# Allocating the small tables first, then a filler, so that the buffers TensorE reads begin at multiples of 512 bytes

## The chip, the core and the metric

The kernel runs on one core of one Trainium2 chip. The metric is the device time of one execution in microseconds (us), and lower is better. The time before is 1228.06 us, the median of three runs.

## The reference, cut to what matters

One transformer layer with layer norms behind both halves. The first half is causal attention in windows of 64 tokens, each window seeing itself and the one before it. The second half is a feed-forward block with eight experts that share their large weights and differ by low-rank terms of rank 16.

```python
x = x_in                                   # (4, 1024, 256)
q, k, v = x @ Wq, x @ Wk, x @ Wv           # 16 query heads, 4 key heads of 128
scores  = q·[k_prev, k] / sqrt(128), masked
out     = softmax(scores) @ [v_prev, v]
x = layernorm(x + out @ Wo)

logits = x @ gate_w.T                      # 8 experts, the best 2 are taken
w = softmax(top2(logits), axis=sequence)
for e in range(8):
    h = silu(x @ w_up.T + 2 * x @ up_A[e].T @ up_B[e].T) * (x @ w_gate.T + 2 * x @ gate_A[e].T @ gate_B[e].T)
    mixed += c[e] * h
    lora  += 2 * (c[e] * h) @ down_A[e].T @ down_B[e].T
x = layernorm(x + mixed @ w_down.T + lora)
```

## The kernel before, in words

All products that need more accuracy than one pass gives are made from parts: every operand is held as a high part and a low part (`HI`, `LO`, type float32r, four bytes a value). The helper `product` (line 76) then issues three matmuls for each chunk of 128 rows: (HI, HI), (HI, LO), (LO, HI), where the first names the part of the stationary operand, which is loaded into the array by a weight load of 128x128, and the second the part of the moving operand, which streams through it. Line 83 is the matmul in it, and nearly all matmuls of the profile carry that line. Transposes (lines 93, 414, 486, 520, 1159) and the scores (line 475) are plain float32 matmuls with 128 moving columns.

**First half** (`attention_phase`). The 4096 tokens run in 16 groups of 256. A loop over the groups holds, on TensorE and for each of four key heads `g`: the transposes of the probabilities (line 486), the scores of the next head (line 475), the query projection two heads ahead (`project_q`, 24 matmuls with 256 moving columns; stationary `wq_sb` in `split_area`, moving `attn_xt`), the head's output (`head_out`, 12 of 256 columns; stationary `attn_v_sb`, moving `turned`) and the output projection of the head before (`project_out`, 24 of 256 columns; stationary `attn_o_sb`, moving `attn_wo_sb`). Once a group come the key projection (`project_k`, 24 like those of the queries), the value projection (`project_v`, 12 of 512 columns; stationary `attn_xt`, moving `wv_sb` in `split_area`) and the transposes of the input and of the group before.

**Second half** (`expert_phase`). The tokens run in 8 groups of 512, two in a loop's turn: `p = 0` reads the turned tokens from `turned`, `p = 1` from `ffn_x1t`. Everything else in the two groups is written by the same code. For each of six blocks `j` of hidden columns, TensorE makes the base products (6 matmuls of 512 columns from the turned tokens, stationary in `split_area`, and 3 from `ffn_z_first`, stationary `up_b_sb` or `gt_b_sb`, for each of up and gate), then the low-rank product down (moving `ffn_parts`, 512 columns), the product down (`down`, 12 matmuls of 256 columns; stationary `ffn_parts`, moving `down_sb` in `split_area`) and the difference between the two experts (moving `ffn_z_delta`).

The order of the work is written out by hand on every engine, with semaphores between engines. Buffers lie in each partition in the order in which the program asks for them, one after the other from byte 16512 on, each rounded up to 32 bytes. The buffers named `attn_...` and `ffn_...` are taken and given back by the two halves, and begin behind the ones that `build` holds throughout (`keep`, `raw`, `split_area`, `up_b_sb`, `gt_b_sb`). The views that are cut from `split_area` all begin at a multiple of 512 bytes from its start, and so do all HI and LO parts, chunks and heads within a buffer, so that the place of a buffer's start beyond a multiple of 512 bytes holds for each of its float32r operands.

Of the kernel before, what the change touches and what calls it, by code (L numbers as in the profile page):

```python
# [16 lines left out]
F32R = mybir.dt.float32r  # L17
BF16 = mybir.dt.bfloat16
# [4 lines left out]
P = 128  # L23
D = 256
DC = D // P
B, T = 4, 1024
HEADS, KV, HD, WIN = 16, 4, 128, 64
GT2 = 512
TT2 = GT2 // P
REP = HEADS // KV  # L30
GT = 256
GW = GT // WIN
NG = B * T // GT
TT = GT // P
NT = B * T // P
E, R, HID = 8, 16, 704
# [5 lines left out]
ER = E * R  # L42
# [3 lines left out]
RAW = max(DC * (HEADS + 2 * KV) * HD, sum(a * b for a, b in FFN_SHAPES))  # L46
SCALE = float(HD) ** -0.5
NEG = -1e30
BIG = 3e38
EPS = 1e-5  # L50
HI, LO = 0, 1
# [111 lines left out]
def select(dve, keep, step, k, first_tile, end_tile):  # L163
# [6 lines left out]
    def routed(instruction):  # L170
        step[0] += 1
        instruction.then_inc(keep.route, 1)
        dve.wait_ge(keep.route, step[0])
# [7 lines left out]
    if k == 1:  # L181
        routed(dve.scalar_tensor_tensor(out=every, in0=chosen[:, 0, tiles, :], scalar=-BIG, in1=every,
                                        op0=ALU.mult, op1=ALU.add))
# [11 lines left out]
def attention_phase(nc, sem, raw, split_area, experts, x, wq, wk, wv, wo, gate_wt, ffn_loads, x1_dram, keep):  # L195
# [4 lines left out]
    ident, ffn_loaded = keep.ident, keep.ffn_loaded  # L200
    top, mask_tok = keep.top, keep.mask_tok
    with ExitStack() as ctx:
        def local(name, shape, dt=F32):
            return ctx.enter_context(nc.sbuf_tensor("attn_" + name, shape, dt))
# [6 lines left out]
        wq_sb, wk_sb, wv_sb = (split_area[:, a:b].rearrange("p (a c n) -> p a c n", a=2, c=DC)  # L211
                               for a, b in ((0, n_q), (n_q, n_q + n_k), (n_q + n_k, n_q + 2 * n_k)))
        wo_sb = local("wo_sb", [P, 2, HEADS, D], F32R)
        gate_sb = local("gate_sb", [P, DC, E])

        x_in = local("x_in", [P, TT, D])
        x_res = local("x_res", [P, TT, D])
# [2 lines left out]
        v_sb = local("v_sb", [P, GW, 2, KV * HD], F32R)  # L220
        q_sb = local("q_sb", [P, GW, REP, WIN])
        neg_s = local("neg_s", [P, 2 * GW, P])
        neg_max = local("neg_max", [P, 2 * GW])
        row_sum = local("row_sum", [P, 2 * GW])
        spare = local("spare", [P, 2 * KV + 1])
        row_inv = local("row_inv", [P, 2 * GW])
        prob = local("prob", [P, 2 * GW, P])
        pt_sb = keep.turned[:, :, :].rearrange("p a (w n) -> p a w n", w=GW)
        x1t_first = keep.turned[:, :, :].rearrange("p a (c n) -> p a c n", c=DC)
        o_sb = local("o_sb", [P, 2, 2, TT, REP, P], F32R)  # L230
        summed = local("summed", [P, TT, D])
        stats = local("stats", [P, TT, 6])
        mean_var = local("mean_var", [P, TT, 2])
        var_eps = local("var_eps", [P, TT])
        minus_half = keep.minus_half
        rstd = local("rstd", [P, TT])
        x1_cur = keep.x1_cur
        x1t = local("x1t", [P, DC, GT])
        mask = local("mask", [P, P])
        mask_first = local("mask_first", [P, P])  # L240
        mask_table = local("mask_table", [P, NG, WIN])
        logits, order = keep.logits, keep.order

        qp = keep.banks[0:2]
# [38 lines left out]
        with nc.Block() as block:  # L283
# [51 lines left out]
            def _(pool):  # L335
                def then_wait(instruction, count):

                    instruction.then_inc(filled, 1)
                    pool.wait_ge(filled, count)
# [9 lines left out]
                for half in range(2):  # L349
# [3 lines left out]
                    then_wait(pool.affine_select(  # L353
                        out=mask[rows, 0:WIN], in_=mask[rows, 0:WIN], compare_op=ALU.is_gt, fill=NEG, base=0,
                        pattern=[[1, WIN]], channel_multiplier=-1), n)
                    for m in (mask, mask_first):
                        n += 1
                        then_wait(pool.affine_select(
                            out=m[rows, WIN:P], in_=m[rows, WIN:P], compare_op=ALU.is_ge, fill=NEG, base=0,
                            pattern=[[-1, WIN]], channel_multiplier=1), n)  # L360
                    table = mask_table[rows, :, :]
                    n += 1
                    then_wait(pool.affine_select(
                        out=table, in_=table, compare_op=ALU.is_gt, fill=NEG, base=0,
                        pattern=[[0, NG], [1, WIN]], channel_multiplier=-1), n)

                first = mask_table[:, :, :].rearrange("p (b g) k -> p b g k", b=B)[:, :, 0, :]
                pool.memset(first, NEG).then_inc(masks_ready, 1)
                pool.wait_ge(masks_ready, 1)
# [363 lines left out]
            def _(dve):  # L733
# [14 lines left out]
                def maxes(i, g):  # L748
                    s = 4 * i + g
                    for b in range(2):  # L750
# [5 lines left out]
                        for t in range(4):  # L756
# [3 lines left out]
                                out=neg_s[:, n, :], in0=sp[b][:, t * P:(t + 1) * P], in1=m[:, :], scale=-SCALE,  # L760
                                scalar=BIG, op0=ALU.add, op1=ALU.min, accum_out=neg_max[:, n:n + 1])
                        last.then_inc(max_done, 1)
# [172 lines left out]
def expert_phase(nc, sem, raw, experts, x1_dram, out, keep):  # L935
# [7 lines left out]
    with ExitStack() as ctx:  # L943
        def local(name, shape, dt=F32):
            return ctx.enter_context(nc.sbuf_tensor("ffn_" + name, shape, dt))
# [7 lines left out]
        ident, x1_in, x1_loaded, top, mask_tok = keep.ident, keep.x1_in, keep.x1_loaded, keep.top, keep.mask_tok  # L953
        minus_half, ident_bf, ones = keep.minus_half, keep.ident_bf, keep.ones
# [8 lines left out]
        y_masked = local("y_masked", [P, 2, GT2])  # L963
        y_parts = local("y_parts", [P, 2, GT2], F32R)
        summed = local("summed", [P, TT2, D])
        stats = local("stats", [P, TT2, 6])
        mean_var = local("mean_var", [P, TT2, 2])
        var_eps = local("var_eps", [P, TT2])
        rstd = local("rstd", [P, TT2])
        spare = local("spare", [P, 1])  # L970
        mask_wide = local("mask_wide", [P, 2, TT2, ER], BF16)
        c_wide = local("c_wide", [P, 2, TT2, P])

        tile_max = local("tile_max", [P, 2 * B])
        seq_max = local("seq_max", [2 * B, 1])
        diag = local("diag", [2 * B, 2 * B])
# [608 lines left out]
def build(nc, x, wq, wk, wv, wo, gate_wt, w_up, w_gate, w_down, up_a, up_b, gate_a, gate_b, down_a, down_b, out):  # L1585

    x1_dram = nc.dram_tensor("x1_dram", [B * T, D], F32, kind="Internal").ap()
    with ExitStack() as ctx:  # L1590
        def sem(name):
            return ctx.enter_context(nc.semaphore(name))

        def sbuf(name, shape, dt=F32):
            return ctx.enter_context(nc.sbuf_tensor(name, shape, dt))

        keep = Named()
        keep.ident, keep.ident_bf, keep.ones = sbuf("ident", [P, P]), sbuf("ident_bf", [P, P], BF16), sbuf("ones", [P, P])
        keep.minus_half = sbuf("minus_half", [P, TT2])  # L1600
        keep.x1_cur = sbuf("x1_cur", [P, TT, D])
        keep.x1_in = sbuf("x1_in", [P, TT2, D])
        keep.turned = sbuf("turned", [P, 2, DC * GT2], F32R)

        keep.logits, keep.same = sbuf("logits", [P, NT * E]), sbuf("same", [P, NT, E])
        keep.chosen = sbuf("chosen", [P, 2, NT, E])
        keep.order, keep.key = sbuf("order", [P, E]), sbuf("key", [P, NT])
        keep.top = sbuf("top", [P, 2, NT])
        keep.mask_tok = sbuf("mask_tok", [P, 2, NT, E], BF16)
        keep.banks = [ctx.enter_context(nc.psum_tensor(f"bank{k}", [P, 512], F32)) for k in range(8)]  # L1610
        keep.ffn_loaded, keep.x1_loaded, keep.x1_stored = sem("ffn_loaded"), sem("x1_loaded2"), sem("x1_stored")
        keep.route, keep.order_ready = sem("route"), sem("order_ready")
        keep.pad_zero = sem("pad_zero")
        keep.x1t_done, keep.x1t_hi, keep.x1t_lo = sem("x1t_done2"), sem("x1t_hi"), sem("x1t_lo")
        keep.z_done, keep.mask_wide_ready, keep.mask_done = sem("z_done"), sem("mask_wide_ready"), sem("mask_done")

        raw = sbuf("raw", [P, RAW])
        split_area = sbuf("split_area", [P, 2 * DC * (HEADS + 2 * KV) * HD], F32R)
        experts = expert_weights(raw, split_area, sbuf("up_b_sb", [P, 2, HPAD], F32R), sbuf("gt_b_sb", [P, 2, HPAD], F32R))  # L1620

        def by_rows(w):
            return w.rearrange("(c p) n -> p c n", p=P)

        r_up, r_gate, r_up_a, r_gate_a, r_up_b, r_gate_b, r_down_a, r_down_b, r_down = experts.raw
        ffn_loads = [
            (r_up, by_rows(w_up)), (r_gate, by_rows(w_gate)), (r_up_a, by_rows(up_a)), (r_gate_a, by_rows(gate_a)),
            (r_up_b[:, 0, :], up_b), (r_gate_b[:, 0, :], gate_b), (r_down_b[:, 0, :], down_b),
        ]

        for r_, w_ in ((r_down_a, down_a), (r_down, w_down)):
            ffn_loads += [(r_[:, 0:HC - 1, :], by_rows(w_[0:WHOLE, :])), (r_[0:HLAST, HC - 1, :], w_[WHOLE:, :]),
                          (r_[HLAST:P, HC - 1, :], w_[WHOLE:, :])]
        attention_phase(nc, sem, raw, split_area, experts, x, wq, wk, wv, wo, gate_wt, ffn_loads, x1_dram, keep)
        expert_phase(nc, sem, raw, experts, x1_dram, out, keep)

# [28 lines left out]
```

## Time and profile before

| | us |
|---|---|
| median of 3 runs | 1228.06 |
| lowest and highest of them | 1225.56, 1229.24 |
| the profiled execution's own time | 1225.99 |
| its span, first to last instruction | 1224.2 |
| TensorE (PE) busy in the span | 1188.4 (97%) |
| weight loads (PEld) busy | 1105.5 (90%) |
| VectorE (DVE) busy | 892.6 (73%) |
| ScalarE (ACT) busy | 664.9 (54%) |
| GpSimd (POOL) busy | 86.9 (7%) |

1.8 us lie outside the span. Matmuls overlap their neighbours, so the length that a row prints for one matmul is not what it costs; the distance from the start of one run of matmuls to the start of the next, divided by their number, is. That distance is called the pace here.

### The profile page before, as it was taken

How to read it: one execution, taken by the hardware profiler on the slowest of the kernel's cores; microseconds unless marked ns; L12 is line 12 of the kernel's file. 1: busy time of each engine (PE TensorE's matmuls, PEld its weight loads, DVE VectorE, ACT ScalarE, POOL GpSimd, SP SyncE). 2: the span in 40 equal slices, each digit the busy share in tenths (PEclk: the TensorE clock that was granted, in tenths of full speed). 3: DMA queues.
4: the chain of work that ended last, by engine and by line, in shares of the span. 5: the costliest groups of instructions: out<-in, count | busy, mean ns of one | idle time of the engine just before them, and what ended most of it. 6: DMA issues, size and time to landing. Idle time of an engine off the chain costs nothing. (4 is left out here: it accounts for less than half of the span.)

```text
span 1224.2 us, 24842 instructions
## 1 busy us (share of the span) xinstructions
PE 1188.4 (97%) x8517; PEld 1105.5 (90%) x8517; DVE 892.6 (73%) x2638; ACT 664.9 (54%) x1857; POOL 86.9 (7%) x111
## 2 busy tenths in 40 slices
PE   7999999999999999999999998799999999999996
PEld 6999999999999999999999998588888888888884
DVE  5686676676676676676666886778878787888876
ACT  5765665665665665655655665444444444444432
POOL 3000000000000000000000000210111111010000
PEclk9999999999999999999999999899999999999998
DMA  5140000000000000000000001100101011010000
GB/s 172 36 132 18 26 2 23 26 0 26 26 0 26 26 0 26 26 0 26 26 0 26 17 1 44 35 18 18 35 18 35 18 41 46 17 34 18 18 18 35
DMA packets 32954, 34.69 MB, mean 28 GB/s; under 512 B 1808, under 2 KB 30608, under 8 KB 32912
## 3 DMA queue, kind: packets, MB, share of 16 engines
q1 hardware_dynamic: 32912, 34.16, 8.6%
q8 instruction: 23, 0.38, 0.1%
q14 instruction: 19, 0.16, 0.0%
HBM read 25.76 MB, written 8.39 MB: 28 GB/s over the span
## 5 line engine op out<-in xcount | busy, mean ns | idle before, releaser
L615 ACT ACTIVATE attn_prob<-attn_neg_s,attn_neg_max 128x128 f32<-128x128 f32 x512 | 198.8, 390 | 117.3 <-DVE attn_neg_max L759 117.3
L83 PE MATMUL bank<-attn_xt,split_area 128*128 128x256 f32 x1920 | 244.7, 283 | 4.8 <-DVE split_area L735 3.2
L83 PEld LDWEIGHTS bank<-attn_xt,split_area 128*128 128x128 f32 x1920 | 231.9, 189 | 5.5 <-issue 5.5
L83 PE MATMUL bank<-attn_wo_sb,attn_o_sb 128*128 128x256 f32 x1536 | 194.7, 282 | 0.0
L83 PEld LDWEIGHTS bank<-attn_wo_sb,attn_o_sb 128*128 128x128 f32 x1536 | 184.6, 188 | 0.1
L1345 ACT ACTIVATE ffn_parts<-raw 128x512 fp32r<-128x512 f32 (+1 forms) x144 | 91.1, 633 | 150.1 <-DVE raw L1431 145.2
L735 DVE TENSOR_TENSOR turned<-bank,turned 128x512 fp32r<-128x512 f32 x130 | 83.7, 686 | 109.0 <-ACT turned L601 105.7
L601 ACT ACTIVATE turned<-bank 128x512 fp32r<-128x512 f32 x128 | 69.8, 594 | 139.4 <-PE bank L486 139.3
L475 PE MATMUL bank<-attn_kt,attn_q_sb 128*128 128x128 f32 x1024 | 126.2, 277 | 0.7 <-ACT attn_q_sb L623 0.7
L475 PEld LDWEIGHTS bank<-attn_kt,attn_q_sb 128*128 128x128 f32 x1024 | 120.7, 194 | 1.0 <-ACT attn_q_sb L623 0.9
L1393 DVE TENSOR_TENSOR ffn_parts<-raw,ffn_parts 128x512 fp32r<-128x512 f32 (+1 forms) x144 | 100.3, 698 | 20.8 <-ACT ffn_parts L1345 19.2
L1423 DVE TENSOR_TENSOR raw<-raw,bank 128x512 f32<-128x512 f32 (+1 forms) x96 | 65.5, 683 | 56.3 <-ACT raw L1335 56.3
L1335 ACT ACTIVATE raw<-bank 128x512 f32<-128x512 f32 (+1 forms) x96 | 57.3, 597 | 87.5 <-PE bank L83 67.3
L83 PE MATMUL bank<-turned,attn_v_sb 128*128 128x256 f32 x768 | 100.7, 280 | 0.8 <-DVE turned L735 0.8
L615 ACT ACTIVATION_READ_ACCUMULATOR attn_prob<-attn_neg_s,attn_neg_max 128x1 f32 x512 | 96.2, 188 | 0.0
L83 PEld LDWEIGHTS bank<-turned,attn_v_sb 128*128 128x128 f32 x768 | 94.4, 188 | 1.1 <-DVE turned L735 1.1
L768 DVE RECIPROCAL attn_row_inv<-attn_row_sum 128x4 f32<-128x4 f32 x128 | 22.7, 177 | 98.7 <-ACT attn_prob L615 98.7
L771 DVE TENSOR_TENSOR attn_prob<-attn_prob,attn_row_inv 128x512 f32<-128x512 f32 x128 | 88.7, 693 | 4.4
L759 DVE CUSTOM_DVE_ANT_0 attn_neg_s<-bank,attn_mask 128x128 f32<-128x128 f32 x384 | 86.5, 286 | 0.3 <-issue 0.3
L735 DVE TENSOR_TENSOR attn_o_sb<-bank,attn_o_sb 128x512 fp32r<-128x512 f32 x128 | 82.4, 686 | 3.2
L83 PE MATMUL bank<-turned,split_area 128*128 128x512 f32 x312 | 82.6, 401 | 0.5 <-PEq L283 0.5
L83 PE MATMUL bank<-ffn_x1t,split_area 128*128 128x512 f32 x312 | 79.5, 390 | 0.0
(160 smaller groups left out, 1822.9 us busy)
## 6 DMA issues: line engine op xcount, KB each, us to landing
attn_x_in<-x SPq DMA_DIRECT2D x16, 256.0 KB, 2.8
attn_x_res<-x SPq DMA_DIRECT2D x16, 256.0 KB, 2.9
x_dram<-x_cur SPq DMA_DIRECT2D x16, 256.0 KB, 2.2
x_in<-x_dram SPq DMA_DIRECT2D x8, 512.0 KB, 4.1
ffn_x_res<-x_dram SPq DMA_DIRECT2D x8, 512.0 KB, 3.9
out<-ffn_summed SPq DMA_DIRECT2D x7, 512.0 KB, 3.2
raw<-wq SPq DMA_DIRECT2D x4, 512.0 KB, 8.2
raw<-wo SPq DMA_DIRECT2D x4, 512.0 KB, 3.4
```

The costliest lines, as they stand in the source:

```text
L83: last = eng.matmul(out, stationary(a, c), moving(b, c), start=start and m == 0, stop=stop and m == n - 1, skip_group_check=True)
L475: last = pe.matmul(sp[b][:, t * P:(t + 1) * P], q_sb[:, w, 2 * pair:2 * pair + 2, :], kt[:, g, w * WIN:w * WIN + 2 * WIN], start=True, sto ...
L601: act.activation(pt_sb[:, HI, 2 * b:2 * b + 2, :].rearrange("p w n -> p (w n)"), po[b][:, :], ACT.Copy).then_inc(pt_hi, 1)
L615: last = act.activation(out, src, ACT.Exp, bias=neg_max[:, n:n + 1], scale=-1.0, accum_out=row_sum[:, n:n + 1])
L735: return dve.tensor_tensor(out, src, hi.bitcast(F32), ALU.subtract)
L759: last = dve.tensor_tensor_reduce(out=neg_s[:, n, :], in0=sp[b][:, t * P:(t + 1) * P], in1=m[:, :], scale=-SCALE, scalar=BIG, op0=ALU.add, ...
L768: dve.reciprocal(row_inv[:, 4 * b:4 * b + 4], row_sum[:, 4 * b:4 * b + 4]).then_inc(inv_done, 1)
L771: dve.tensor_tensor(tiles, tiles, row_inv[:, 4 * b:4 * b + 4].unsqueeze(2).to_broadcast([P, 4, P]), ALU.mult).then_inc(prob_ready, 1)
L1335: act.activation(gated[rows_of(j), k, :], sums(j)[0], ACT.Silu).then_inc(silu_done, 1)
L1345: act.activation(parts[rows, j % 2, k, HI, :], gated[rows, k, :] if k < 2 else mixed_sb[rows, 0, :], ACT.Copy).then_inc(part_hi, 1)
L1393: return dve.tensor_tensor(out_, src, hi.bitcast(F32), ALU.subtract)
L1423: dve.tensor_tensor(gated[rows, k, :], gated[rows, k, :], sums(j)[1], ALU.mult).then_inc(gate_done, 1)
```

## The change

No instruction is added, taken away or moved: the sequences on all five engines are the same, apart from line numbers that shift by one or two. What changes is where buffers lie. The routing tables, `ident_bf` and `minus_half` are allocated first, then a filler `lead` of 48 floats that nobody reads, and the large buffers behind it; in each half the small statistics are moved behind the large buffers.

```diff
+LEAD = 48
...
-        gate_sb = local("gate_sb", [P, DC, E])
...
-        neg_max = local("neg_max", [P, 2 * GW])
-        row_sum = local("row_sum", [P, 2 * GW])
-        spare = local("spare", [P, 2 * KV + 1])
-        row_inv = local("row_inv", [P, 2 * GW])
...
-        stats = local("stats", [P, TT, 6])
-        mean_var = local("mean_var", [P, TT, 2])
-        var_eps = local("var_eps", [P, TT])
...
-        rstd = local("rstd", [P, TT])
...
         mask_table = local("mask_table", [P, NG, WIN])
+        neg_max = local("neg_max", [P, 2 * GW])
+        row_sum = local("row_sum", [P, 2 * GW])
...
+        rstd = local("rstd", [P, TT])
+        gate_sb = local("gate_sb", [P, DC, E])
...
+        mask_wide = local("mask_wide", [P, 2, TT2, ER], BF16)
+        c_wide = local("c_wide", [P, 2, TT2, P])
+
         stats = local("stats", [P, TT2, 6])
...
-        keep.ident, keep.ident_bf, keep.ones = sbuf("ident", [P, P]), sbuf("ident_bf", [P, P], BF16), sbuf("ones", [P, P])
-        keep.minus_half = sbuf("minus_half", [P, TT2])
-        keep.x1_cur = sbuf("x1_cur", [P, TT, D])
-        keep.x1_in = sbuf("x1_in", [P, TT2, D])
-        keep.turned = sbuf("turned", [P, 2, DC * GT2], F32R)
...
+        keep.ident_bf, keep.minus_half = sbuf("ident_bf", [P, P], BF16), sbuf("minus_half", [P, TT2])
+        sbuf("lead", [P, LEAD])
+        keep.ident, keep.ones = sbuf("ident", [P, P]), sbuf("ones", [P, P])
+        keep.x1_cur = sbuf("x1_cur", [P, TT, D])
+        keep.x1_in = sbuf("x1_in", [P, TT2, D])
+        keep.turned = sbuf("turned", [P, 2, DC * GT2], F32R)
```

The start of each buffer that a matmul or a transpose reads, in bytes beyond a multiple of 512 (worked out from the order and the sizes):

| buffer | before | after |
|---|---|---|
| `split_area` (all large weights), `up_b_sb`, `gt_b_sb`, `attn_wo_sb` | 320 | 0 |
| `ffn_x1t`, `ffn_z_first`, `ffn_z_delta`, `ffn_parts`, `ffn_y_parts` | 320 | 0 |
| `attn_xt`, `attn_v_sb`, `attn_q_sb`, `attn_kt`, `attn_x_in` | 384 | 0 |
| `turned`, `x1_cur`, `x1_in` | 416 | 0 |
| `attn_o_sb`, `attn_prob`, `ffn_c_wide`, `ffn_mask_wide` | 32 | 0 |
| `attn_x1t` | 192 | 0 |
| `ident` | 128 | 0 |
| `ident_bf` | 128 | 32 |
| `attn_gate_sb` | 320 | 320 |

A window of keys in `attn_kt` begins at a multiple of 256 bytes from that buffer's start, before and after.

## Rows read from the trace of the kernel before

**Rows 1.** The page: busy time by engine, and the granted clock in 40 slices.

```profile
PE 1188.4 (97%) x8517; PEld 1105.5 (90%) x8517; DVE 892.6 (73%) x2638; ACT 664.9 (54%) x1857; POOL 86.9 (7%) x111
...
PEclk9999999999999999999999999899999999999998
```

**Rows 2.** Windows, PE alone: stretch, length, PE busy (instructions), granted clock, DMA share, GB/s.

```profile
122.40:734.00 611.60, 611.60 (x5146) 1.00 0.05 16
734.00:826.00 92.00, 81.71 (x489) 0.96 0.10 32
826.00:1224.00 398.00, 384.20 (x2010) 0.99 0.09 27
```

**Rows 3.** Timeline of PE, an attention group: start, length, engine, line, operation, out<-in, count.

```profile
602.63 3.07 PE L83 MATMUL bank<-attn_xt,split_area 128*128 128x256 f32 x24
605.54 1.57 PE L83 MATMUL bank<-turned,attn_v_sb 128*128 128x256 f32 x12
606.94 3.00 PE L83 MATMUL bank<-attn_xt,split_area 128*128 128x256 f32 x24
609.78 0.60 PE L520 MATMUL bank<-ident,x_cur 128*128 128x128 f32 x4
610.13 3.05 PE L83 MATMUL bank<-attn_wo_sb,attn_o_sb 128*128 128x256 f32 x24
613.02 1.04 PE L486 MATMUL bank<-ident,attn_prob 128*128 128x128 f32 x8
...
615.60 2.97 PE L83 MATMUL bank<-attn_xt,split_area 128*128 128x256 f32 x24
618.41 1.58 PE L83 MATMUL bank<-turned,attn_v_sb 128*128 128x256 f32 x12
619.82 2.95 PE L83 MATMUL bank<-split_area,attn_xt 128*128 128x512 f32 x12
622.61 0.95 PE L528 MATMUL bank<-attn_gate_sb,attn_x1t 128*128 128x8 f32 x8
...
633.21 2.99 PE L83 MATMUL bank<-attn_wo_sb,attn_o_sb 128*128 128x256 f32 x24
636.05 1.03 PE L486 MATMUL bank<-ident,attn_prob 128*128 128x128 f32 x8
```

**Rows 4.** Timeline of PE, second half: runs of the group p = 0, then p = 1.

```profile
1028.08 1.57 PE L83 MATMUL bank<-turned,split_area 128*128 128x512 f32 x6
1029.49 0.86 PE L83 MATMUL bank<-ffn_z_first,up_b_sb 128*128 128x512 f32 x3
1030.19 1.56 PE L83 MATMUL bank<-turned,split_area 128*128 128x512 f32 x6
...
1035.03 1.59 PE L83 MATMUL bank<-split_area,ffn_parts 128*128 128x256 f32 x12
1036.46 0.86 PE L83 MATMUL bank<-ffn_z_delta,up_b_sb 128*128 128x512 f32 x3
...
1046.20 1.52 PE L83 MATMUL bank<-ffn_x1t,split_area 128*128 128x512 f32 x6
1047.56 0.84 PE L83 MATMUL bank<-ffn_z_first,up_b_sb 128*128 128x512 f32 x3
1048.24 1.52 PE L83 MATMUL bank<-ffn_x1t,split_area 128*128 128x512 f32 x6
...
1051.42 0.28 PE L1038 MATMUL bank<-split_area,ffn_parts 128*128 128x256 f32 x1
...
1052.14 0.86 PE L83 MATMUL bank<-ffn_z_delta,up_b_sb 128*128 128x512 f32 x3
```

**Rows 5.** Groups by line, PE: line, operation, out<-in, shape, count | busy, mean ns | idle before.

```profile
L83 PE MATMUL bank<-turned,split_area 128*128 128x512 f32 x312 | 82.6, 401 | 0.5 <-PEq L283 0.5
...
L83 PE MATMUL bank<-split_area,ffn_parts 128*128 128x256 f32 x480 | 63.8, 283 | 0.0
...
L83 PE MATMUL bank<-ffn_z_first,up_b_sb 128*128 128x512 f32 x144 | 41.0, 393 | 1.7 <-DVE ffn_z_first L1393 1.7
```

More of the change, by code:

```diff
@@ L241, in attention_phase @@
         mask_table = local("mask_table", [P, NG, WIN])
+        neg_max = local("neg_max", [P, 2 * GW])
+        row_sum = local("row_sum", [P, 2 * GW])
+        spare = local("spare", [P, 2 * KV + 1])
+        row_inv = local("row_inv", [P, 2 * GW])
+        stats = local("stats", [P, TT, 6])
+        mean_var = local("mean_var", [P, TT, 2])
+        var_eps = local("var_eps", [P, TT])
+        rstd = local("rstd", [P, TT])
+        gate_sb = local("gate_sb", [P, DC, E])
         logits, order = keep.logits, keep.order
@@ L970, in expert_phase @@
         spare = local("spare", [P, 1])
-        mask_wide = local("mask_wide", [P, 2, TT2, ER], BF16)
-        c_wide = local("c_wide", [P, 2, TT2, P])
         tile_max = local("tile_max", [P, 2 * B])
```

## The prediction

> **What bounds the kernel now.** I read the page first. TensorE is busy for 1188.4 us of the 1224.2 us span, and the next engine, DVE, for 892.6 us; the granted clock stands at 9 (90% or more) in nearly every slice [rows 1]. The table by stretches says where that is complete: from 122.4 to 734.0 us, which is attention, PE has no idle time at all, at a granted clock of 1.00, the upper level of 2.4 GHz. In the second half it is busy for 384.2 of 398.0 us [rows 2]. So the time of attention is the sum of the paces of its matmuls and nothing else, and an edit which leaves every instruction in place can only act through those paces. Waits, DMA and the other engines need no further look: they are covered by PE as long as PE is not made much faster.
>
> The next view is the timeline of PE, from which paces follow as (next run's start minus this run's start) / count. A run behind float32 transposes or scores begins with one longer gap: the query run at 602.63 takes 605.54 - 602.63 = 2.91 us for 24 matmuls, the key run at 606.94, which has no float32 ahead, 2.84 us or 118.3 ns each, so the longer gap is about 2.91 - 23 x 0.118 = 0.20 us [rows 3].
>
> **Does the place of a buffer matter at all?** The trace has a control for this. The groups p = 0 and p = 1 of the second half run the same code from different buffers. Six matmuls from `turned` (416 bytes beyond a multiple of 512, against 320 for their weights) take 1029.49 - 1028.08 = 1.41 us, the same six from `ffn_x1t` (320 against 320) 1047.56 - 1046.20 = 1.36 us, that is 235 and 226.7 ns each. The three `ffn_z_first` behind them take 0.70 us against 0.68 us [rows 4]. So the place can matter, by some 3%.
>
> What about it matters isn't said by one pair, so I set the paces beside the table of starts. Two kinds:
>
> - 512 columns: equal starts of the two operands (320 and 320) give 226.7 ns; unequal ones give 235 (`turned`) and, for the value projection with 320 against 384, (622.61 - 619.82) / 12 = 232.5 ns [rows 3, 4].
> - 256 columns: equal starts (`down`, 320 and 320) settle at 120 ns: six matmuls from 1051.42 to 1052.14, one row standing for six alike [rows 4]. Unequal ones are quicker: keys 118.3; head output (606.94 - 605.54) / 12 = 117; output projection (636.05 - 633.21) / 12 / 2 = 118.3; and one query run in each group, that at 615.60, with 2.81 us, (2.81 - 0.20) / 23 = 113.5 ns, the quickest of all, with the same starts as the slower query runs [rows 3].
>
> So with equal starts a matmul takes about what its columns need at 2.4 GHz plus the time of 32 columns: 256 + 32 = 288 columns are 120.0 ns, 512 + 32 = 544 are 226.7 ns. Long matmuls gain by equal starts, short ones lose. After the change every such pair has equal starts, at 0. My forecast takes the two classes that have equal starts today as the model for all.
>
> **The change part by part.** No instruction is added, removed or moved, and no wait. The moved statistics and tables are read and written by DVE, ACT and POOL, which have the cover of a gapless PE; I cost them at nothing, and a loss of a few ns each there would stay under DVE's 73%. Transposes and scores, float32 with 128 columns, run the same way against stationary tiles at 32, 384 or 416; I leave them at nothing too. `attn_kt`, whose windows begin at multiples of 256 bytes in any case, belongs here.
>
> Attention, one group of 256 tokens, if each pace goes to 120 and 226.7 ns:
> - Query runs, four. At 120 ns one takes 0.20 + 23 x 0.120 = 2.96 us. Three stand at 2.91 (+0.05 each), one at 2.81 (+0.15): +0.30.
> - Key run: 24 x 0.120 = 2.88 against 2.84: +0.04.
> - Head output, four runs of 12: 1.44 against 1.40 to 1.41: +0.14.
> - Output projection, four runs of 24: two behind transposes take 2.89 (613.02 - 610.13, and one like it), against 2.96: +0.14; one of 2.84 goes to 2.88, +0.04; the fourth, 2.93, to 2.96, +0.03. Sum +0.21.
> - Value projection: 12 x 0.2267 = 2.72 against 2.79: -0.07.
>
> That is +0.62 us for a group. Of 16 groups the first runs in a start with waits, so I count 15: +9.3 us, all of it on the path, as PE has no gap to take it up [rows 2].
>
> Second half: 312 matmuls from `turned` [rows 5] are 52 runs of six, each going from 1.41 or 1.40 to 1.36: 52 x 0.045 = -2.3 us. The `ffn_z_first` of p = 0 are half of 288, or 48 runs of three, at -0.02: -1.0. `down` already has equal starts, and so have `ffn_parts` and `ffn_z_delta`: nothing. PE is idle for 3.5% there, so a part of these 3.3 us may turn into waiting for ACT and DVE; I count -3.0.
>
> Sum: 9.3 - 3.0 = +6.3 us. On the profiled execution (1225.99 us) that is 1232.3; that execution is 2 us under the median of 1228.06, on which the sum gives 1234.4. I forecast **1234 us**, slower by 0.5%.
>
> The price of aligned pairs at 0 instead of 320 is shown by no row: nothing that a float32r matmul reads begins at a multiple of 256 or 512 today. The bounds from rows: from above 120 and 232.5 ns everywhere (no gain in long matmuls, +0.07 us back in each group), +10.4 us; from below the quickest paces, 113.5 and 226.7 ns (first rival). I take the value of the equal pairs because those rows differ from the new state in the common offset only.
>
> **The rivals.**
>
> *A common start at a multiple of 512 is better in itself, and the kernel gets faster.* Then the 120 ns of `down` come from its start at 320, not from the equality. For: the quick query run shows that 113.5 ns is reachable, and 32 columns of four bytes are 128 bytes, as if a read that begins off a multiple of 128 cost one more piece. Against: output projection and head output begin at 320 and 416 and are quicker than 120, which one more piece for each would not allow, and the keys' moving operand is at a multiple of 128 and is no quicker. Price at 113.5 and 226.7: a group's query runs -0.30, keys 24 x 0.1135 = 2.72, -0.12, head output 1.36, -0.18, output projection -0.08 twice, -0.12 twice, -0.40, values -0.07: -1.07, x 16 = -17 us. In the second half `down` is 480 / 12 = 40 runs [rows 5] going from 1.43 (1036.46 - 1035.03) to 1.36, -2.8, and the -3.0 from above. Together -23: 1205 us. It decides if the paces of aligned pairs fall under 118 ns. The Trainium skill (TensorE: Matmul & The Clock Gate, section Wait — 56ns, not 53.3ns?) has 215.7 ns for back-to-back matmuls of 512 columns in a warm array, measured with bf16; this trace never shows less than 226.7 for float32r, and at the page's pace about 1600 long matmuls would give a further 18 us, an estimate from that page.
>
> *Nothing changes.* The paces would belong to the order of instructions (which run follows which) and not to addresses, as the two paces of query runs with the same starts suggest. Against it stands the control p = 0 / p = 1. Then 1226 to 1229 us, today's runs. The pair 226.7 / 235 ns speaks against that page's rule as the whole story.
>
> **How the numbers follow.** A measurement of this kernel can tell about 0.3%, or 3.7 us, from no change. Slower as forecast: 0.47, own range 1231 to 1239. Faster: 0.33, mostly around 1205, less if only some classes gain, more if the long matmuls get under 226.7. No change: 0.20. The range reaches over all three: from 1203 (the faster rival at its bound, 1205, with the spread of runs) to 1239 (median + 10.4). Left out is a gain beyond the quickest pace seen today.
>
> **What would show it.** In the timeline after: query, key, head and output runs of 2.96, 2.88, 1.44 and 2.96 us, value runs of 2.72, and p = 0 showing 1.36 and 0.68 like p = 1. If `down`, whose operands keep equal starts and move from 320 to 0, changes its 120 ns, the common offset matters and the first rival holds, whatever the total. If query runs keep 2.91 and 2.81, neither offset nor equality sets the pace.

## The result and the profile after

| | before | after |
|---|---|---|
| median of 5 runs, us | 1228.06 | 1234.05 |
| lowest and highest, us | 1225.56, 1229.24 | 1233.69, 1236.22 |
| profiled execution, its span, us | 1225.99, 1224.2 | 1234.75, 1232.9 |

The ratio is 1.0057, with a 95% interval of 1.0046 to 1.0068: the changed kernel is slower by 6 us. The page of the kernel after, with its busy times, answers to [rows 1]:

```profile
PE 1197.4 (97%) x8517; PEld 1117.9 (91%) x8517; DVE 892.0 (72%) x2638; ACT 665.4 (54%) x1857; POOL 85.9 (7%) x111
```

The instruction counts are the same on every engine, DVE, ACT and POOL are within 1 us of before, and PE is busy 9 us longer. The table by stretches says where (stretch, length, PE busy with the instructions in it, granted clock, DMA share, GB/s):

```profile
122.40:734.00 611.60, 611.60 (x5075) 1.00 0.05 16
```

In the same 611.6 us of attention, without a gap and at the same full clock, 5075 matmuls were done where [rows 2] had 5146. So on average a matmul got dearer. The timeline of PE over one group after the change is the counterpart of [rows 3]:

```profile
610.34 3.12 PE L84 MATMUL bank<-attn_xt,split_area 128*128 128x256 f32 x24
613.29 1.60 PE L84 MATMUL bank<-turned,attn_v_sb 128*128 128x256 f32 x12
614.73 3.04 PE L84 MATMUL bank<-attn_xt,split_area 128*128 128x256 f32 x24
617.61 0.60 PE L521 MATMUL bank<-ident,x_cur 128*128 128x128 f32 x4
617.97 3.12 PE L84 MATMUL bank<-attn_wo_sb,attn_o_sb 128*128 128x256 f32 x24
620.92 1.04 PE L487 MATMUL bank<-ident,attn_prob 128*128 128x128 f32 x8
...
623.50 3.12 PE L84 MATMUL bank<-attn_xt,split_area 128*128 128x256 f32 x24
626.46 1.60 PE L84 MATMUL bank<-turned,attn_v_sb 128*128 128x256 f32 x12
627.90 2.91 PE L84 MATMUL bank<-split_area,attn_xt 128*128 128x512 f32 x12
630.65 0.95 PE L529 MATMUL bank<-attn_gate_sb,attn_x1t 128*128 128x8 f32 x8
...
641.38 3.04 PE L84 MATMUL bank<-attn_wo_sb,attn_o_sb 128*128 128x256 f32 x24
644.26 1.04 PE L487 MATMUL bank<-ident,attn_prob 128*128 128x128 f32 x8
```

From start to start: query run 2.95 us (and the one that had 2.81 before, in the same slot at 623.50, 2.96), keys 2.88, head output 1.44, output projection 2.95 and 2.88, values 2.75. Every run of 256 columns stands at 120 ns for a matmul, plus the longer gap behind float32.

The second half after the change, against [rows 4]:

```profile
1038.35 1.52 PE L84 MATMUL bank<-turned,split_area 128*128 128x512 f32 x6
1039.71 0.84 PE L84 MATMUL bank<-ffn_z_first,up_b_sb 128*128 128x512 f32 x3
1040.39 1.52 PE L84 MATMUL bank<-turned,split_area 128*128 128x512 f32 x6
...
1045.15 1.60 PE L84 MATMUL bank<-split_area,ffn_parts 128*128 128x256 f32 x12
1046.58 0.86 PE L84 MATMUL bank<-ffn_z_delta,up_b_sb 128*128 128x512 f32 x3
...
1056.23 1.52 PE L84 MATMUL bank<-ffn_x1t,split_area 128*128 128x512 f32 x6
1057.59 0.84 PE L84 MATMUL bank<-ffn_z_first,up_b_sb 128*128 128x512 f32 x3
```

The six matmuls from `turned` take 1.36 us like the six from `ffn_x1t`, the `ffn_z_first` behind them 0.68, and `down` keeps its 1.43.

The profiled pair differs by 8.7 us of span, the medians by 6. The transposes of the next group's tokens mark the stretches; these are the first two of before, of after, and of the second profile of the changed kernel that was taken with the experiments:

```profile
753.65 1.04 PE L93 MATMUL bank<-ident,x_in 128*128 128x128 f32 x8
794.69 1.03 PE L93 MATMUL bank<-ident,x_in 128*128 128x128 f32 x8
```

```profile
763.34 1.04 PE L94 MATMUL bank<-ident,x_in 128*128 128x128 f32 x8
806.49 1.04 PE L94 MATMUL bank<-ident,x_in 128*128 128x128 f32 x8
```

```profile
763.40 1.03 PE L94 MATMUL bank<-ident,x_in 128*128 128x128 f32 x8
804.51 1.03 PE L94 MATMUL bank<-ident,x_in 128*128 128x128 f32 x8
```

Up to the first mark, which is attention, the change costs 763.34 - 753.65 = 9.7 us. From the second mark to the end it gives back (1224.2 - 794.69) - (1232.9 - 806.49) = 3.1 us. Between the marks lies the hand-over from one half to the other, with waits and a lower clock: 41.0 us before, 43.2 after, and 41.1 in the other profile of the same changed kernel. The 2 us there vary from execution to execution and are not the change's. In that other profile, with a span of 1231.6 us, the stretch behind the second mark is 1231.6 - 804.51 = 427.1 us long. Compared with before at a like hand-over, the second half thus gives back 429.5 - 427.1 = 2.4 us, where the first pair shows 3.1.

### The profile page after: what moved, and what is told of

Its sections match the earlier page's. It is cut to its first block and busy times, and to the rows that moved or that the text cites. A ratio compares the mean times of both kernels' runs of the same rounds, so it can differ in the third digit from the quotient of the medians.

```text
span 1232.9 us, 24842 instructions
## 1 busy us (share of the span) xinstructions
PE 1197.4 (97%) x8517; PEld 1117.9 (91%) x8517; DVE 892.0 (72%) x2638; ACT 665.4 (54%) x1857; POOL 85.9 (7%) x111
## 5 line engine op out<-in xcount | busy, mean ns | idle before, releaser
L84 PE MATMUL bank<-attn_xt,split_area 128*128 128x256 f32 x1920 | 250.1, 287 | 4.6 <-DVE split_area L736 3.0
L84 PEld LDWEIGHTS bank<-attn_xt,split_area 128*128 128x128 f32 x1920 | 237.3, 193 | 5.3 <-issue 5.3
L84 PE MATMUL bank<-attn_wo_sb,attn_o_sb 128*128 128x256 f32 x1536 | 198.4, 285 | 0.0
L84 PEld LDWEIGHTS bank<-attn_wo_sb,attn_o_sb 128*128 128x128 f32 x1536 | 188.5, 192 | 0.1
L84 PE MATMUL bank<-turned,attn_v_sb 128*128 128x256 f32 x768 | 102.7, 283 | 0.8 <-DVE turned L736 0.8
```

The source lines that it names most:

```text
L84: last = eng.matmul(out, stationary(a, c), moving(b, c), start=start and m == 0, stop=stop and m == n - 1, skip_group_check=True)
```

## The experiments

Theory A: what sets the pace of a float32r matmul is how the start of the moving operand lies to that of the stationary one, modulo 512 bytes. Theory B: it is the common place of both beyond a multiple of 512. Theory C: only the order of instructions counts.

**Equal starts without any alignment.** In the kernel before, one line moves: `gate_sb` (64 bytes) goes behind `attn_xt`, which therefore begins at 320 like the weights.

```diff
-        gate_sb = local("gate_sb", [P, DC, E])
...
         xt = local("xt", [P, 2, DC, GT], F32R)
+        gate_sb = local("gate_sb", [P, DC, E])
```

> The kernel before, with gate_sb allocated behind attn_xt instead of ahead of attn_x_in, so that attn_x_in, attn_x_res and attn_xt begin at 320 instead of 384 beyond a multiple of 512, like split_area. Nothing is at a multiple of 512. Theory A (equal starts of the two operands set the pace): query and key runs settle at 120 ns, 2.95 and 2.88 us; the value run falls from 2.79 to 2.72; head output and output projection keep 1.40 and 2.89. Sum per group +0.30 + 0.04 - 0.07 = +0.27 us, x 15 = +4 us, about 1232 against 1228. Theory B (a common start at a multiple of 512 slows the short matmuls): all runs as before, 1228. Theory C (order of instructions alone): 1228, runs as before.

Measured: 1230.97 us against 1228.25, ratio 1.0022 (1.0012 to 1.0032). The timeline of PE in that run:

```profile
605.81 3.12 PE L83 MATMUL bank<-attn_xt,split_area 128*128 128x256 f32 x24
608.77 1.57 PE L83 MATMUL bank<-turned,attn_v_sb 128*128 128x256 f32 x12
610.18 3.03 PE L83 MATMUL bank<-attn_xt,split_area 128*128 128x256 f32 x24
613.05 0.60 PE L520 MATMUL bank<-ident,x_cur 128*128 128x128 f32 x4
613.40 3.05 PE L83 MATMUL bank<-attn_wo_sb,attn_o_sb 128*128 128x256 f32 x24
616.29 1.03 PE L486 MATMUL bank<-ident,attn_prob 128*128 128x128 f32 x8
...
623.23 2.93 PE L83 MATMUL bank<-split_area,attn_xt 128*128 128x512 f32 x12
626.00 0.96 PE L528 MATMUL bank<-attn_gate_sb,attn_x1t 128*128 128x8 f32 x8
```

Query run 2.96, keys 2.87, as in the changed kernel; head output 1.41 and output projection 2.89, as before. `attn_xt` was made equal to its weights, and of the runs of 256 columns only those that read it went to 120 ns, with nothing at a multiple of 512. B and C fall for queries and keys. The value run reads the same two buffers and went to 2.77 us, less than half of the way from 2.79 to the 2.72 that A expected. The medians differ by 2.7 us where A's sum was 4; in the profile the first mark stands at 757.52, 3.9 us behind that of before.

**All starts equal, 32 bytes off.**

```diff
-LEAD = 48
+LEAD = 56
```

> The changed kernel with a filler of 56 floats instead of 48: all those buffers begin 32 bytes beyond a multiple of 512, still equal to each other. Theory A: as the changed kernel, 120 ns for 256 columns and 226.7 ns for 512, 1234 us. Theory B: the common start leaves the multiple of 512, so the paces go back towards those of before (113 to 118 and 233 ns), about 1228. A theory that a start off a multiple of 64 costs one more piece for each read: 512 columns at about 233, 256 at 123 to 127, over 1240.

Measured: 1233.87 us, ratio 1.0044 (1.0029 to 1.0059), like the changed kernel. Three rows of its timeline, a query run, a head run and the keys:

```profile
611.52 3.12 PE L84 MATMUL bank<-attn_xt,split_area 128*128 128x256 f32 x24
614.47 1.60 PE L84 MATMUL bank<-turned,attn_v_sb 128*128 128x256 f32 x12
615.91 3.04 PE L84 MATMUL bank<-attn_xt,split_area 128*128 128x256 f32 x24
```

2.95 and 1.44 us again. The common offset, here a multiple of 32 and no more, costs and saves nothing that can be told (1233.87 against 1234.05 us): B falls, and so does a price for starts off 64. That agrees with the lines of 16 bytes that the Trainium skill names (SBUF — State Buffer, Specifications (TRN2)): starts at 0 and at 32 are alike.

**Other differences.** Six kernels keep the changed kernel's second half and put the small tables of the attention half between the large buffers, so that the three classes get differences (moving minus stationary) of their choice. The first has `attn_xt` at 128, `attn_o_sb` at 256 and `attn_v_sb` at 320:

```diff
         wo_sb = local("wo_sb", [P, 2, HEADS, D], F32R)
...
+        spare = local("spare", [P, 2 * KV + 1])
+        stats = local("stats", [P, TT, 6])
         xt = local("xt", [P, 2, DC, GT], F32R)
+        neg_max = local("neg_max", [P, 2 * GW])
+        row_sum = local("row_sum", [P, 2 * GW])
+        gate_sb = local("gate_sb", [P, DC, E])
+        o_sb = local("o_sb", [P, 2, 2, TT, REP, P], F32R)
+        row_inv = local("row_inv", [P, 2 * GW])
+        mean_var = local("mean_var", [P, TT, 2])
+        v_sb = local("v_sb", [P, GW, 2, KV * HD], F32R)
...
```

> The changed kernel with starts in attention that differ: moving minus stationary is 128 bytes for queries and keys (attn_xt at 128, weights at 0), 192 for head output (turned 0, attn_v_sb 320), 256 for the output projection (attn_wo_sb 0, attn_o_sb 256). The second half keeps 0. Theory A: all three leave 120 ns; they come to between 113.5 and 118.5 ns, which is 2.81 to 2.92 us for a query run, 1.36 to 1.41 for a head run, 2.81 to 2.92 for an output run behind transposes, and 1212 to 1230 us in all. The value run (starts differ) returns to about 2.79. Theory B: as soon as a start leaves the multiple of 512 the pace changes, whatever the difference: same direction here. Theory C: 120 ns stays.

> As the run with 128, 192 and 256, with differences of 192 (queries and keys), 256 (head output) and 64 bytes (output projection). Theory A: all three between 113.5 and 118.5 ns, the output projection as the query runs of the kernel before with the same difference of 64, 113.5 or 118. Theory C: 120 ns stays. 1212 to 1230 us under theory A, 1234 under C.

> The changed kernel with differences (moving minus stationary) of 320 bytes for queries and keys, 320 for head output and 384 for the output projection. So far a difference of 0 gave 120 ns, 256 gave 119 to 120, 128 gave 118.5, 64 and 192 gave 113.5 in some runs and 118 in others. If the pace depends on the difference modulo 256 and odd multiples of 64 are the good ones, queries and head output come to 113.5 to 118 here and the output projection (384, like 128) to 118.5: about 1221 us. If it depends on the difference modulo 512 in another way, nothing can be said from the rows, between 113.5 and 120. If only the order mattered: 120.

> The changed kernel with a difference of 448 bytes, which is 64 the other way round, for all three. If odd multiples of 64 are good: 113.5 to 118 for all three, about 1219 us. If it matters which operand is ahead: the mirror of 64 need not be good, up to 120 ns and 1234 us.

> The changed kernel with a difference of 192 bytes for all three classes. Theory A (the difference sets the pace whatever the buffers): queries and keys as measured with 192, 115.5 ns on average, head output as measured with 192, 114.8, and the output projection joins them at 113.5 to 116 instead of 120. Sum over 1920, 768 and 1536 matmuls against the changed kernel: 1920 x 4.2 + 768 x 5.2 + 1536 x 5 ns = 20 us less, about 1214. If classes differ by more than the difference, the output projection stays at 118 to 120 and the time is about 1221.

> The changed kernel with differences that are odd multiples of 32 bytes: 96 for queries and keys, 160 for head output, 224 for the output projection. The kernel before had 32 for head output and 288 for the output projection, with 117.4 ns both. If what counts is only how far the pair is from equal, between 115 and 118 everywhere, about 1224 us; if a half step of 64 costs one more piece, 117 to 119, about 1228.

Single runs: 1226.47, 1220.06, 1226.36, 1219.67, 1218.89 and 1230.27 us in this order. PE's busy time of each class, from the groups by line (which give 244.7, 100.7 and 194.7 us in the kernel before), sorted by the difference:

| difference, bytes | queries and keys, 1920 | head output, 768 | output projection, 1536 |
|---|---|---|---|
| 0 (after) | 250.1 | 102.7 | 198.4 |
| 0 (all at 32) | 249.9 | 102.8 | 198.4 |
| 0 (`attn_xt` alone, at 320) | 250.6 | | |
| 32 | | 100.7 (before) | |
| 64 | 244.7 (before) | | 192.3 |
| 96 | 250.0 | | |
| 128 | 247.4 | | |
| 160 | | 101.2 | |
| 192 | 242.0, 243.3 | 98.8, 100.3 | 192.4 |
| 224 | | | 195.8 |
| 256 | | 102.1 | 198.2 |
| 288 | | | 194.7 (before) |
| 320 | 243.1 | 102.1 | |
| 384 | | | 196.5 |
| 448 | 244.4 | 99.8 | 192.5 |

As an example, the rows of the run with 192, 256 and 64 (line, engine, operation, shape, count, busy us, mean ns of one, idle before):

```profile
L84 PE MATMUL bank<-attn_xt,split_area 128*128 128x256 f32 x1920 | 242.0, 283 | 4.5 <-DVE split_area L736 3.0 <-DVE attn_v_sb L736 1.6
L84 PE MATMUL bank<-attn_wo_sb,attn_o_sb 128*128 128x256 f32 x1536 | 192.3, 280 | 0.0
L84 PE MATMUL bank<-turned,attn_v_sb 128*128 128x256 f32 x768 | 102.1, 282 | 0.8 <-DVE turned L736 0.8
```

The difference moves the pace in every class. Odd multiples of 64 are good in queries, keys and output projection (5 to 8 us less in one class, 6 in the other, than at 0), 128 and 384 are between, and 256 is nearly as dear as 0. Two differences 256 bytes apart came out alike, 0 and 256 in the output projection (198.4 and 198.2) and 64 and 320 in queries and keys (244.7 and 243.1), so as far as these rows go the pattern repeats after 256 bytes already. Head output follows less clearly: 102.1 at 320, although its runs there take 1.41 us from start to start as in the kernel before, and at the same 192 it gave 98.8 in one kernel and 100.3 in two executions of another. So the difference is not all that sets the pace. Busy time also adds up printed lengths, and the kernel with 192 everywhere gave 243.3 us for queries and keys in one execution and 241.6 in another, so one or two us between rows say little. The buffers that the scores read moved too in these six; the scores were busy for 125.0 to 126.2 us, against 126.2 before.

Several expectations failed: 256 was to leave 120 ns and hardly did, 96 is as dear as 0 (250.0), and the times of three kernels came out above the forecast (1226.36 for 1221, 1218.89 for 1214, and 1230.27 for 1224 to 1228).

**The term of the second half alone.** The changed kernel, with `turned` moved by 96 bytes and `attn_v_sb` with it, so that the head output stays equal:

```diff
+        o_sb = local("o_sb", [P, 2, 2, TT, REP, P], F32R)
+        neg_max = local("neg_max", [P, 2 * GW])
+        spare = local("spare", [P, 2 * KV + 1])
+        v_sb = local("v_sb", [P, GW, 2, KV * HD], F32R)
...
-        keep.ident_bf, keep.minus_half = sbuf("ident_bf", [P, P], BF16), sbuf("minus_half", [P, TT2])
-        sbuf("lead", [P, LEAD])
+        keep.minus_half = sbuf("minus_half", [P, TT2])
+        sbuf("lead", [P, 8])
...
         keep.turned = sbuf("turned", [P, 2, DC * GT2], F32R)
+        keep.ident_bf = sbuf("ident_bf", [P, P], BF16)
+        sbuf("lead2", [P, 40])
```

> The changed kernel with turned (and x1_cur, x1_in, ident, which only transposes read) at 96 beyond a multiple of 512 and attn_v_sb, attn_kt, attn_q_sb at 96 too: the head output keeps equal starts, at 96, and only the group p = 0 of the second half gets back the difference of 96 that it had in the kernel before. It measures the term of -3.0 us by itself. Theory A: attention as in the changed kernel, 120 ns and 46.79 us a group; runs of six from turned 1.40 to 1.41 us, ffn_z_first behind them 0.70. By the prediction's sum 1234 + 3.0 = 1237; if the second half gives most of it back as waits for DVE and ACT, 1234 to 1236.

> The changed kernel once more, as the base of this call: 1234 us, 46.79 us a group.

Measured on one chip: 1236.43 us against 1233.33 for the changed kernel, ratios to before 1.0072 (1.0059 to 1.0084) and 1.0047 (1.0034 to 1.0060). The timeline shows the old runs of p = 0 back:

```profile
1030.03 1.57 PE L84 MATMUL bank<-turned,split_area 128*128 128x512 f32 x6
1031.44 0.86 PE L84 MATMUL bank<-ffn_z_first,up_b_sb 128*128 128x512 f32 x3
1032.14 1.56 PE L84 MATMUL bank<-turned,split_area 128*128 128x512 f32 x6
```

1.41 and 0.70 us. By the medians the equal starts in the second half are worth 1236.43 - 1233.33 = 3.1 us. Not all that PE saves on its matmuls arrives in the time. These are the stretches from the second mark to the end in the kernel before, the two profiles of the changed kernel and this run (stretch, length, PE busy with the instructions in it, granted clock, DMA share, GB/s):

```profile
794.69:1224.20 429.51, 415.51 (x2177) 0.99 0.08 26
806.49:1232.90 426.41, 410.82 (x2177) 0.99 0.08 26
804.51:1231.60 427.09, 412.63 (x2177) 0.99 0.08 26
805.91:1235.50 429.59, 415.86 (x2177) 0.98 0.08 26
```

Length minus busy time is idle time: 14.0 and 13.7 us in the first and the last, 15.6 and 14.5 in the two of the changed kernel. Between 0.5 and 1.9 us thus went into waiting. PE's waits for `ffn_y_parts`, which DVE writes, came to 3.1 and 2.9 us in the one pair and 4.5 and 3.7 in the other.

**A version that beats both.** The kernel with 192 everywhere in attention and 0 in the second half, timed; and the same with `down_sb` and `down_b` shifted by 192 bytes in `split_area`, so that the short products of the second half get a difference too while the long ones keep 0.

```diff
+    at[0] += 48
     w.down = parts(HC, D)
+    at[0] += 80
...
+    at[0] += 48
     w.down_b = parts(D)
```

> The kernel with a difference of 192 bytes in attention and 0 in the second half, timed: 1219 us against 1228 of before, a ratio of 0.992 to 0.994; faster than both kernels.

> As m7_timed, and down_sb and down_b moved by 192 bytes within split_area, so that the products down and fold (544 and 96 matmuls of 256 columns) get a difference of 192 too; the 512-column products of the second half keep 0. Theory A: down leaves 119.4 for 113.5 to 117.8 ns, 640 x 2 to 6 ns = 1.3 to 3.8 us less on PE, of which PE's waits in the second half may take back a part: 1215 to 1219 us. Theory C or a pace that is special to ffn_parts: 119.4 ns stays, 1219.

Measured: 1217.84 us, ratio 0.9928 (0.9914 to 0.9943), and 1215.15 us, ratio 0.9909 (0.9893 to 0.9925). The second run's timeline, a run of `down` and what follows:

```profile
1034.12 1.58 PE L84 MATMUL bank<-split_area,ffn_parts 128*128 128x256 f32 x12
1035.53 0.84 PE L84 MATMUL bank<-ffn_z_delta,up_b_sb 128*128 128x512 f32 x3
1036.21 0.84 PE L84 MATMUL bank<-ffn_z_delta,gt_b_sb 128*128 128x512 f32 x3
```

`down` takes 1.41 instead of 1.43 us, and the three long matmuls behind it 0.68 instead of 0.70. So with short pairs apart and long pairs equal the kernel is 0.9% faster than before, and 1.5% faster than with all starts equal (1215.15 / 1233.33).

## Why the prediction was right, and where a step was not

- *Every pace of 256 columns goes to 120 ns.* Shown: query, key, head and output runs were forecast at 2.96, 2.88, 1.44 and 2.96 us and are 2.95 to 2.96, 2.88, 1.44 and 2.95.
- *+9.3 us in attention.* Measured 9.7 us up to the hand-over. The value run was forecast at 2.72 and came out at 2.75: its gain was mis-sized, 0.04 instead of 0.07 us, which over 15 groups is the 0.4 us between forecast and measurement.
- *-3.0 us in the second half.* Measured 3.1 us by the medians of the experiment and by the first profiled pair, 2.4 us by the pair with a like hand-over. The forecast took 0.3 us off for waits; PE stood idle for 0.5 to 1.9 us longer. The term of 1.0 us for `ffn_z_first` had no reason behind it: its own operands have equal starts in both groups and in both kernels. The 0.02 us a run came all the same, with the run ahead of it (see the last section).
- *The common start at 0 is no different from 320.* This was the one price that no row showed. It is shown now by equal starts at 320 (queries and keys), at 32 and at 0, with the same 120 ns. So the step was a choice that proved right, and not one that the rows before had shown. The stated range, 1203 to 1239 us, would have held any of the three outcomes; the paces are what speaks for the mechanism.
- *"Long matmuls gain by equal starts, short ones lose"* held for the edit, but as a rule it failed. Short matmuls are as slow at a difference of 96 and nearly as slow at 256, and the value run, long and with unequal starts, took 2.75 us (618.49 - 615.74 in the run with 192, 256 and 64), as quick as with equal ones. Two classes with the same difference were enough to foretell the sum and too few for the rule.
- *The first rival* named 113.5 ns as within reach at an aligned start. Runs at differences of 64 and 192 reach it or come near it (2.81 and 2.83 us for a query run); none of the common starts that were tried (0, 32 and, for queries and keys, 320) does. The price of this rival counted 16 groups where the forecast counted 15, which makes it about 1 us too large.
- *The second rival* rested on a rule of the Trainium skill (SBUF — State Buffer, Who interferes with whom): two independent read ports of PE, so that the moving operand and the weights don't meet. Moving one buffer by 64 bytes against the other took queries from 2.91 to 2.96 us, with the same instructions and the same neighbours. The measurement decides: the pace depends on how the two operands lie to each other. That the two reads meet somewhere is the reading that fits; where they do was not settled. The rival's other half, that the order of instructions counts, is not wholly wrong, as the last section shows.

## What to carry to other kernels

Where PE has no gaps, look at start-to-start paces, not at printed durations, and compare stretches that run the same code from different buffers: they show what the addresses cost. For float32r matmuls choose the start of the moving operand against that of the weights; for short ones here, odd multiples of 64 bytes apart were good, and aligning everything to the same boundary was among the worst choices for them. An alignment that is round for one operand alone, seen without its partner, says nothing.

## What the hardware showed unexpectedly

With the same buffers and the same difference, runs settle at one of two paces and stay there: at a difference of 192 in the timed kernel one query run takes 626.47 - 623.64 = 2.83 us and another 646.18 - 643.27 = 2.91 us.

```profile
623.64 2.98 PE L84 MATMUL bank<-attn_xt,split_area 128*128 128x256 f32 x24
626.47 1.57 PE L84 MATMUL bank<-turned,attn_v_sb 128*128 128x256 f32 x12
...
643.27 3.08 PE L84 MATMUL bank<-attn_xt,split_area 128*128 128x256 f32 x24
646.18 1.53 PE L84 MATMUL bank<-turned,attn_v_sb 128*128 128x256 f32 x12
```

The same slots show the same pace in every group, so it isn't chance; what picks it stays open. If all runs took the quicker one, attention would save a further 0.08 us for each run that now takes the slower. Equal starts take that choice away: there every run settles at 120 ns.

The run ahead counts as well. `ffn_z_first` has the same starts as its weights in both groups, yet before the change three of its matmuls took 0.70 us behind `turned` and 0.68 behind `ffn_x1t` [rows 4]. `ffn_z_delta`, with equal starts too, took 0.70 us behind `down` in the changed kernel and 0.68 once `down` had been moved by 192 bytes. In both cases the run ahead had another pace, while the run's own operands lay to each other as before. Why is open.
